# Reordered issue of a decoder layer: one score block a projection part earlier, weight loads at the end of each head pair

### What does this kernel compute?

```python
x = x + attn(layernorm(x), w_qkv, w_out)      # causal, 16 heads of 64
x = x + xattn(layernorm(x), ctx, Wq, bq, Wk, bk)
x = x + ffn(layernorm(x), ...)                # 8 experts, rank 8, chosen by a gate

# attn
qkv = (x @ w_qkv).reshape(b, s, 3, HEADS, HEAD_DIM)
scores = jnp.einsum('bqhd,bkhd->bhqk', q / scale, k)
scores = jnp.where(causal_mask, scores, NEG)
out = jnp.einsum('bhqk,bkhd->bqhd', softmax(scores), v).reshape(b, s, HIDDEN)
return out @ w_out
# xattn: the softmax of (ctx Wq' + bq)(ctx Wk' + bk)' over 1024 positions, applied to layernorm(x)
```

### What was edited?

It edits only the texts of the orders, so the same instructions are issued. In PE's body S7 moves from behind P200 to ahead of it, and S0+ and S1+ from behind P210 to behind P211. In ACT's body the loads WI0 and WI1 move from behind E11 to the end, one pair further ahead (the first such pair goes to ACT's start), and WN0 and WN1 come earlier. In the tails G3 goes ahead of B01, KL and JL0 go from behind X3 to behind R3, and QL1 and QH1 swap places with JL2 and JH2, R5 going behind both; QL3 goes ahead of RA0.

```diff
 PE_BODY = """
     S2 P000+ P001+ P002+ S3 P003+ P010+ M1- S4 P011+ P012+ P013+ P100+ S5 P101+ P102+ P103+ P110+ M0 S6 WC++
-    P111+ P112+ P113+ P200+ S7 P201+ P202+ P203+ P210+ S0+ S1+ P211+ P212+ P213+
+    P111+ P112+ P113+ S7 P200+ P201+ P202+ P203+ P210+ P211+ S0+ S1+ P212+ P213+
 """
 ACT_BODY = """
-    E00 E01 CH21 E10 E11 WI0++ WI1++ E20 E21 WI2++ CH00+ E30 E31 OH1- WN0++ E40 E41 CH01+ WN1++ E50 E51 CH10+ WN2++ OH0
-    E60 E61 CH11+ E70 E71 CH20+
+    E00 E01 CH21 E10 E11 WN0++ E20 E21 WI2++ CH00+ WN1++ E30 E31 OH1- E40 E41 CH01+ E50 E51 CH10+ WN2++ OH0 E60 E61
+    CH11+ E70 E71 CH20+ WI0+++ WI1+++
 """
 PE_TAIL = """
-    S2 S3 M1- S4 G0 S5 G1 M0 S6 G2 B00 S7 B01 G3 B10 B11 M1 B20 N0 B21 N1 B30 N2 B31 N3 B40 N4 B41 N5 B50 N6 B51 N7
+    S2 S3 M1- S4 G0 S5 G1 M0 S6 G2 B00 S7 G3 B01 B10 B11 M1 B20 N0 B21 N1 B30 N2 B31 N3 B40 N4 B41 N5 B50 N6 B51 N7
 DVE_TAIL = """
-    L70- L71- X1 CL21 R0 L00 L01 X2 R1 X3 KL L10 L11 R2 JL0 L20 L21 R3 OL1- X4 L30 L31 R4 QL0 JL1 X5 L40
-    L41 R5 JL2 QL1 OL0 X6 L50 L51 R6 QL2 JL3 X7 L60 L61 R7 RA0 L70 L71 QL3 RA1 LB0 OL1 CX0 LL0 LB1 CR0 RA2 CX1 CLO0
+    L70- L71- X1 CL21 R0 L00 L01 X2 R1 X3 L10 L11 R2 L20 L21 R3 KL JL0 OL1- X4 L30 L31 R4 QL0 JL1 X5 L40
+    L41 QL1 JL2 R5 OL0 X6 L50 L51 R6 QL2 JL3 X7 L60 L61 R7 QL3 RA0 L70 L71 RA1 LB0 OL1 CX0 LL0 LB1 CR0 RA2 CX1 CLO0
 ACT_TAIL = """
-    E00 E01 CH21 E10 E11 E20 E21 KH JH0 E30 E31 OH1- E40 E41 QH0 JH1 E50 E51 JH2 QH1 OH0 E60 E61 QH2 JH3 E70 E71
+    E00 E01 CH21 E10 E11 E20 E21 KH JH0 E30 E31 OH1- E40 E41 QH0 JH1 E50 E51 QH1 JH2 OH0 E60 E61 QH2 JH3 E70 E71
 ACT_START = """
-    AX0+ AX1+ AX2+ WN0+ AX3+ WN1+ AX4+ WN2+ AX5+ AX6+ AX7+ CH00+ CH10+ CH20+ CH01+ WN0++ WN1++ CH11+ WN2++ CH21+
+    AX0+ AX1+ AX2+ WN0+ AX3+ WN1+ AX4+ WN2+ AX5+ AX6+ AX7+ CH00+ CH10+ CH20+ CH01+ WN0++ WN1++ CH11+ WN2++ CH21+ WI0+++ WI1+++
```

### Where does the old version spend its time?

The page is one execution under the profiler, slowest core; times in us unless marked ns, Lnnn a source line. Parts: engine busy times, 40 slices in busy tenths (PEclk is TensorE's granted clock), DMA queues, the critical chain, the costliest instruction groups (busy, mean ns, idle before and its releaser), DMA issues.

```text
span 2562.4 us, 38106 instructions
## 1 busy us (share of the span) xinstructions
PE 2373.5 (93%) x14435; PEld 1167.4 (46%) x14435; DVE 1814.0 (71%) x3457; ACT 821.6 (32%) x1629; POOL 706.4 (28%) x981
## 2 busy tenths in 40 slices
PE   3888789799999999999999999989999999999997
PEld 1333344454444444454454444445454444445444
DVE  6666778756967777756886777775696777776567
ACT  2444333422213333422213344342221433442120
POOL 3232334224302222213411222222431222221220
PEclk9999999999999999999999999999999999999997
DMA  8698888966737777885755777796673687787543
GB/s 218 165 173 154 186 182 182 252 149 147 148 105 140 146 152 141 167 212 132 159 121 114 155 142 153 147 216 155 147 148 105 140 156 142 143 169 183 115 75 107
DMA packets 983131, 393.50 MB, mean 154 GB/s; under 512 B 936796, under 2 KB 946012, under 8 KB 982948
## 3 DMA queue, kind: packets, MB, share of 16 engines
q1 hardware_dynamic: 977908, 372.72, 68.8%
q10 hardware_dynamic: 5040, 18.35, 2.6%
HBM read 122.56 MB, written 33.55 MB: 61 GB/s over the span
## 4 chain that ended last, share of the span: by engine, by line
PE 63%; DVE 19%; DMA 7%; issue 4%; ACT 3%; POOL 2%; SPq 1%; ACTq 0%; DVEq 0%; POOLq 0%
PE ps_p L590 10%; PE ps_p L591 10%; PE ps_p L592 10%; PE ps_o L678 6%; PE ps_s L650 6%; PE ps_s L590 6%; PE ps_s L592 6%; PE ps_s L591 6%; DMA r<-pn 5%; DVE pn L930 3%; DVE bn L935 2%; DVE peak L970 2%; DVE vn L1204 2%; PE ps_s L655 1%; ACT probs L833 1%
## 5 line engine op out<-in xcount | busy, mean ns | idle before, releaser
L1225 POOL TENSOR_SCALAR pn<-probs,rden 128x640 f16<-128x640 f32 (+7 forms) x512 | 391.7, 777 | 1200.7 <-DVE rden L982 676.2
L833 ACT ACTIVATE probs<-ps_s,low,sizes 128x640 f32<-128x640 f32 (+7 forms) x512 | 421.4, 826 | 759.1 <-DVE low L973 636.9
L930 DVE SCALAR_TENSOR_TENSOR pn<-probs,rden,pn 128x640 f16<-128x640 f32 (+7 forms) x512 | 444.3, 904 | 149.6 <-POOL pn L1225 148.0
L590 PE MATMUL ps_p<-r,w 128*128 128x512 f16 x1344 | 512.1, 381 | 0.2
L591 PE MATMUL ps_p<-r,w 128*128 128x512 f16 x1344 | 511.8, 381 | 0.0
L592 PE MATMUL ps_p<-r,w 128*128 128x512 f16 x1344 | 511.3, 380 | 0.0
L970 DVE TENSOR_REDUCE peak<-ps_s 128x2 f32<-128x1280 f32 (+3 forms) x128 | 241.5, 1886 | 97.6 <-PE ps_s L655 96.4
L650 PE MATMUL ps_s<-qk 64*128 64x512 f16 (+3 forms) x2304 | 235.6, 329 | 56.1 <-ACT probs L833 48.0
L678 PE MATMUL ps_o<-r,vn 128*64 128x512 f16 (+3 forms) x2208 | 210.1, 348 | 44.5 <-issue 44.5
L592 PEld LDWEIGHTS ps_p<-r,w 128*128 128x128 f16 x1344 | 132.0, 98 | 160.5 <-issue 3.3
L590 PE MATMUL ps_s<-r,pn 128*128 128x512 f16 x512 | 194.3, 379 | 9.9 <-DMA pn<-pn 9.9
(11 more groups left out here) (191 smaller groups left out, 3536.7 us busy)
## 6 DMA issues: line engine op xcount, KB each, us to landing
w<-w_pairs SPq DMA_DIRECT2D x72, 512.0 KB, 4.2
r<-wo_pairs SPq DMA_DIRECT2D x16, 1024.0 KB, 6.3
w_raw<-in_x SPq DMA_DIRECT2D x32, 512.0 KB, 4.4
out<-r SPq DMA_DIRECT2D x32, 512.0 KB, 2.9
w_pairs<-w SPq DMA_DIRECT2D x24, 512.0 KB, 4.2
qk<-in_x SPq DMA_DIRECT2D x24, 512.0 KB, 4.4
w_raw<-in_ctx_t SPq DMA_DIRECT2D x16, 512.0 KB, 5.6
late<-in_w_out ACTq DMA_DIRECT2D x13, 512.0 KB, 3.9
```

What stands on the lines that cost most here:

```text
L590: pe.matmul(ps, lh, rh, start=start and k == ks[0], stop=False)
L833: act.activation(probs_part(q, j, w), ps_s[:, j, scores(q)], ACT.Exp, bias=low[:, n % 2, i:i + 1], scale=sc(n), accum_out=den[:, n % 2, i: ...
L930: dve.scalar_tensor_tensor(out=to, in0=bank, scalar=scale, in1=rounded, op0=ALU.mult, op1=ALU.subtract).then_inc(ok, 1)
L1225: pool.tensor_scalar(to, src, scale, 1.0, ALU.mult, ALU.mult).then_inc(ok, 1)
```

### What were the times without the change?

| | |
|---|---|
| time, median of 3 | 2562.47 us (2559.04 to 2564.23) |
| the profiled execution's own time | 2564.23 us |
| its span | 2562.4 us |
| granted TensorE clock, mean | 0.976 of full speed |
| PE busy | 2373.5 us (93%) |
| DVE busy | 1814.0 us (71%) |
| ACT busy | 821.6 us (32%) |
| POOL busy | 706.4 us (28%) |
| the chain that ended last, by engine | PE 63%, DVE 19%, DMA 7%, issue 4%, ACT 3% |

### What was predicted before the run?

TensorE was taken to set the pace in batches 1 to 3, with waits for M1 in batch 0. Terms of about +17 - 16 + 5.5 = +6 us gave 2568 us, between 2545 and 2588 us; slower 0.44.

### Faster or slower?

The kernel now needs 0.59% more time.

| | before | after |
|---|---|---|
| time, median of 10 runs | 2556.55 us (2549.60 to 2564.23) | 2569.45 us (2564.62 to 2576.14) |
| the profiled execution: time, span | 2564.23, 2562.4 us | 2571.34, 2569.5 us |
| PE busy | 2373.5 us (93%) | 2369.3 us (92%) |
| DVE busy | 1814.0 us (71%) | 1794.6 us (70%) |

The kernel became slower: ratio 1.0059, 95% interval 1.0047 to 1.0072, about 15 us (the medians of the ten runs each are 12.9 us apart; the ratio rests on more runs). The profiled execution of before lies at the top of its ten runs, so the two profiles differ by only 7 us.

What follows compares the result with a forecast made beforehand.

Steps and rivals of the forecast that it cites:

- S7 waits for the exponentials: Batches 1 to 3: S7 waits about 0.95 us for block 6's exponentials, 0.65 to 1 us a pair net, +14 to +20 us.
- the last transposed load arriving late for M1: As S0 moves one part back, this load may come up to 0.3 us too late for M1 in each pair.
- Weight loads out of the way of the transposed load: Batch 0: WI0 and WI1 issued 6 to 10 us earlier cut M1's wait 2.5 to 3.5 us a pair, -13 to -20 us.
- the pair of the prediction: Batch 0 pair with WI0 and WI1 issued at 365.4 us, where M1 then waits 4.76 us.
- The 32.5 us: TensorE's wait for M1 in batch 0 before the change, nine times, as the prediction read it.
- A later S7 hides in batch 0: Batch 0: TensorE already waits 32.5 us for M1, so a later S7 hides in that wait.
- The start: Kernel start: the exponentials wait for the weight splits, +1.5 us.
- The tails: Batch ends: G3 before B01 leaves nothing between S7 and G3 to hide the last context quarter's preparation, +1 us each, +4.
- The strongest way to the other side: M1's batch 0 wait nearly vanishes, -25 us, S7 costs only 0.4 us a pair: about 2548 us; faster by over 0.2%, 0.34.

### Why was the prediction right in its direction and short in size?

**The outcome.** The forecast was 2568 us and slower, about +6 us on a time before of 2562 us. The change took 2569.45 us against 2556.55 us in ten runs each, ratio 1.0059 (1.0047 to 1.0072), about +15 us. That the absolute time came within 2 us is luck: the time before, a median of three, was 6 us above that of the ten runs, and the change cost more than twice the forecast. The main cause of the slowdown is that two parts of the change cost more than the third gave back. With only the three tails' edits the kernel was 17 us slower (ratio 1.0067). With only TensorE's body order, where the last score block S7 comes one projection part earlier, it was 12 us slower (1.0047). With only the earlier weight loads it was 11 us faster (0.9956).

Gaps here are counted from the time at which the matmul before would have been followed by the next without a wait.

**S7 waits for the exponentials: right, and a little too dear.** The prediction set 4.9 us of peak and exponentials against three parts of 1.3 us and forecast a stall of about 0.95 us, 0.65 us net in a pair. In the trace after, the gap ahead of S7 is 0.97 us in all 21 pairs of batches 1 to 3, where it was 0.10 us. With S0 and S1 moved but S7 left where it was, the gap stayed at 0.10 us and the kernel took the same time (0.9992, 0.9974 to 1.0010), so S7's place is the cause. The 21 pairs took 10.5 us more, where +14 to +20 had been forecast. The step that failed is the last transposed load arriving late for M1, put at up to 0.3 us a pair: from the last split of the probabilities to M1 it takes 8.3 us in most pairs, before and after, and M1's gap is 0.10 us in 17 of 18 cases. What the sum left out is that the gaps ahead of S4, the score block behind M1, gave back 4.7 us.

**Weight loads out of the way of the transposed load: right in mechanism, but only in part by M1's wait.** The prediction took 13 to 20 us off M1's wait in batch 0. Those pairs took 384.8 us before and 365.8 us after. With the moved loads (and the earlier sizing of the weights) alone they took 365.4 us, with TensorE's order alone 388.9 us, so it is ScalarE's order. From the last split to M1 it took 10.6 to 11.5 us in pairs 2 to 4 before, and 7.0 to 8.6 us after. The profile of before lies on the high side, though: in six profiles with batch 0's order untouched (before among them) these pairs took 372.4 to 384.8 us, 378.5 us on average, and against that the gain is 13 us. In the pair of the prediction the last transposed load, issued by SyncE, took 11.4 us to land beside ScalarE's two loads of 512 KB, and 6.9 us when the last of these landed 2 us after its issue. The Trainium skill, "DMA: Bandwidth & Descriptors", "Issuing engines are not separate DMA queues", says that transfers started by ScalarE and SyncE end up on the same 16 DMA engines and interleave; the trace agrees, as these 11.4 and 6.9 us show.

**Part of that gain is not M1's wait.** The 32.5 us that the prediction read as M1's wait in batch 0 reach into its tail. In the pairs alone it was 25.1 us; after, M1 waits 13.8 us there, 11.3 us less, which is below the 13 to 20 us of the forecast. In one pair the wait even rose, from 5.7 to 7.4 us. Another 7.1 of the 19.0 us is the same matmuls done faster: PE was busy for 333.13 us of these pairs before and 326.04 us after, and the time at half the clock fell from 34 to 16 us (mean granted clock 0.96 and 0.98). The prediction did not name the clock.

**A later S7 hides in batch 0: true only with the loads moved.** With the loads moved these pairs took 365.4 us without the new TensorE order and 365.8 us with it. With TensorE's order alone they took 388.9 us, more than in any of the six profiles with the old one; as one of its waits was 15.5 us and it is one profile, that cost stays open.

**The start: right in kind, forecast at half its size.** It forecast +1.5 us, the exponentials waiting for the weight splits; it measured +2.9 us. ScalarE issues the loads added to its start at 81.38 us and the first exponential follows at 83.04 us, behind VectorE's split of the weights, where it stood at 80.13 us.

**The tails: wrong in mechanism and size.** The prediction put +4 us on them, since with G3 ahead of B01 nothing would cover the preparation of the last quarter of the context. The four tails took 12.7 us more, and in none of them did G3 wait: it follows S7 without a gap. The wait that was forecast, 0.5 to 0.95 us in each tail, shows with G3 moved alone (3.3 us in four tails). In the whole change two other things happen.

First, B10 overwrites the buffer that RA0 on VectorE reads (1.28 us; it takes the result of B00 and B01, block 0 of the output projection), and RA0 needs B01: G3 had stood between B01 and B10 and covered it. With that one edit alone the gap ahead of B10 was 1.55 us in each tail, where there was none, and the tails took 6.8 us more (time ratio 1.0022, 0.9999 to 1.0044).

Second, the swap of QH1 and QL1 with JH2 and JL2 delays G2: its gap is 1.90 us in each tail, where it was 0.70. G2 needs both pairs: QH1 and QL1 take the quarter before out of the buffer, JH2 and JL2 split the quarter that G2 reads. Before, the split (JH2 line 881, JL2 line 1157) began ahead of QH1 (line 889) while M0 was still going; first the kernel before, then the one after:

```profile
1104.87 1.06 ACT L881 ACTIVATE ctx_hi<-w_raw 128x1024 fp32r<-128x1024 f32 x1 [0.67 <-PE ps_o L592]
1106.64 0.84 ACT L889 ACTIVATE qk_pair<-ps_o,sizes 128x256 fp32r<-128x256 f32 x2 [0.71 <-PE ps_o L678]
1108.53 0.35 PE L590 MATMUL ps_o<-ctx_hi,wc_hi 128*128 128x256 f32 x1 [0.54 <-DVE qk_pair L1165]
```

```profile
1099.26 0.84 ACT L889 ACTIVATE qk_pair<-ps_o,sizes 128x256 fp32r<-128x256 f32 x2 [1.03 <-PE ps_o L678]
1099.99 1.05 ACT L881 ACTIVATE ctx_hi<-w_raw 128x1024 fp32r<-128x1024 f32 x1
1101.08 1.22 DVE L1157 TENSOR_TENSOR ctx_lo<-w_raw,ctx_hi 128x1024 fp32r<-128x1024 f32 x1
1102.36 0.39 PE L590 MATMUL ps_o<-ctx_hi,wc_hi 128*128 128x256 f32 x1 [1.74 <-DVE ctx_lo L1157]
```

QH1 waits for M0 (line 678), and with the swap the whole split stands behind it: from M0's end to G2 it takes 3.2 us, where it took 2.0 us.

The two together are about 1.55 + 1.20 = 2.75 us in a tail, 11.0 of the 12.7 us. KL and JL0, VectorE's low parts of the context's weights and first quarter, delay G0 by up to 2.5 us in some tails when they go behind R3, but B00, which had waited up to 2.5 us for its weights, then waits less: with G3 ahead of B01 and these two moved the tails took 6.2 us more, no more than with G3 alone.

**What the first explanation of the tails missed.** The wait at B10 was first put down to RA0 behind QL3 (the step that takes G3's result), as the two had swapped places. It stayed at 1.55 us with that swap undone and G3 still ahead of B01. With the swap kept and G3 behind B01 it rose to 3.2 us and the kernel took 28 us more (1.0111): RA0 then stands behind G3's own follow-up work. The two edits interact, and adding up their prices one by one would have misled.

**What stays open.** The tails' edits without G3 ahead of B01 cost 28 us in the time and 24 us in the trace; the tails' edits together 17 and 12 us. The few us between were not followed up. The swap of QH1 and QL1 with JH2 and JL2 was not run alone: its 1.20 us are read from the waits. Nor were the moved loads run apart from the earlier sizing of the weights.

**The sum.** The forecast was +17 - 16 + 5.5 us. By the two profiles it was +10.5 - 19.0 + 15.6 us, which is the 7 us between these two executions. Against the averages of the profiled kernels with the same order in the stage (378.5 us for batch 0's pairs, 968.5 us for the pairs of the later batches, 1120.1 us for the tails) it was +11.6 - 12.7 + 17.2, 16 us, close to the 15 us of the times. So S7 and the weight loads nearly cancel, as forecast, and the direction comes from the start and the tails. It was right with luck: the tails' term had the right sign, but its mechanism did not act in the changed kernel, and two others cost nearly three times as much. The strongest way to the other side was given as 2548 us; its own terms, -25 us and 21 times 0.4 us with the +5.5 us kept, make 2551 us.

### What carries over to other kernels?

Before moving a step in one engine's order, write down what it was covering: a matmul group that stands between a result and the next write of the same buffer hides the reader on another engine, and moving it away made that reader's 1.28 us visible in full here. For a step that waits on a chain of other engines, compare the chain's length with the work left between, as with 4.9 us against 5.2 or 3.9 us here, and multiply by the number of repetitions. Where a change bundles several moves, take it apart by stage: here one part was worth keeping alone (2546.14 us).

### What did the runs show of the hardware?

A long stall of TensorE cost more than its length. Behind M1's wait of 4.33 us, which ends at 1085.77 us in the trace of before, the granted clock is 0.50, the 1.2 GHz level, for the first stretch of M1; behind no wait, at 947 us, it is 1.00, the 2.4 GHz level (the windows 947.00 to 951.00 and 1085.50 to 1089.50 us; columns: length, busy time and count of PE, PEld, DVE, ACT and POOL, then granted clock, DMA share, GB/s):

```profile
947.00:951.00 4.00, 4.00 (x41) 2.20 (x42) 3.33 (x8) 1.11 (x3) 0.69 (x2) 1.00 0.85 209
1085.50:1089.50 4.00, 3.73 (x18) 1.90 (x20) 2.99 (x6) 1.85 (x5) 0.99 (x2) 0.50 0.91 132
```

The 48 matmuls of M1 took 4.41 us wherever they had not waited. After nine waits of 3.31 to 6.27 us in the trace of before they took 5.95 to 7.36 us in eight cases and 4.41 us in one. In batch 0's pairs, where such waits come in most pairs, 34 us went by at the half clock before the change, 16 us after, and 48 us with TensorE's body order alone, where one wait was 15.5 us long. The ten runs of before range over 14.6 us, the six with the moved loads alone over 4.4 us; these runs do not show why.
